# A two-layer graph network: bias set-up moved early, two projections and a first product moved in TensorE's order, 14 unread matmuls added

### Which function is being tuned?

```python
h = jnp.maximum(_layernorm(x, axis=-1), 0.0)
# layer 0
XW = jnp.einsum('bnf,fo->bno', h, W)
s_j = jnp.einsum('bnf,f->bn', XW, a_j)
s_i = jnp.einsum('bnf,f->bn', XW, a_i)
den = jnp.exp(s_i[:, :, None] + s_j[:, None, :] + bias_a[None, None, :])
num = jnp.einsum('bik,bkj->bij', A, den)
att = jnp.where(num != 0, den / jnp.where(num != 0, num, 1.0), 0.0)
x = x + jnp.einsum('bij,bjf->bif', A, jnp.einsum('bij,bjf->bif', att, XW)) + bias_W
# layer 1
h = jnp.maximum(_layernorm(x, axis=-1), 0.0)
graph_o = jnp.einsum('bnm,bmo->bno', adj, jnp.einsum('bnf,of->bno', h, W1)) + bias1
x = x + jnp.where(graph_o >= 0, graph_o, prelu_a[0] * graph_o)
```

### Which lines change?

Three things change. The second layer's bias is set up earlier on GpSimd and ScalarE, and ScalarE's copy of the column sums of batch 2 goes ahead of the negative part of batch 0. TensorE begins product 0 behind the first chunk of the row sums of batch 1 and 14 new matmuls whose result nothing reads; the other three chunks and the column sums of batch 1 come behind it. And both halves of Y of batch 0 come between the third and the fourth chunk of the row sums of batch 2.

```diff
@@ gpsimd
             variance1(0)
+            set_up_bias()
             e_parts(0)
...
             lower_part(0, 1)
-            set_up_bias()
             e_parts(2)
@@ scalar
             row_exponentials(1)
+            set_up_bias()
             column_exponentials(1)
             normalise(0, 0)
             upper_part(0, 0)
             copy_sum(1)
             normalise(0, 1)
             upper_part(0, 1)
             relu_centred(2)
             keep_turned(1)
             row_exponentials(2)
             relu_centred(3)
-            set_up_bias()
             copy_product(0, 0)
             copy_product(0, 1)
             column_exponentials(2)
+            copy_sum(2)
             negative(0, 0)
-            copy_sum(2)
             keep_turned(2)
@@ tensor
+            def keep_warm(n):
+                for i in range(n):
+                    mm(GT[:, i % 2, :], ones_sb[:], adj_hi[0][:, 0:HT, i % T, :], start=True, stop=True)
...
-            row_sums(1, range(0, 3))
-            column_sums(1)
+            row_sums(1, range(0, 1))
+            keep_warm(14)
             for h in range(2):
                 product(0, h, range(0, HT), (0,))
-            row_sums(1, range(3, CHUNKS))
+            row_sums(1, range(1, CHUNKS))
+            column_sums(1)
+            product(0, 0, range(0, HT), (1,))
             turn_sum(1)
-            product(0, 0, range(0, HT), (1,))
             weighted(1)
             spread_projection(1)
             product(0, 1, range(0, HT), (1,))
             for part in range(2):
                 for h in range(2):
                     product(0, h, range(HT, T), (part,))
 
-            row_sums(2)
+            row_sums(2, range(0, 3))
             pe.wait_ge(bias_ready, 3)
             project(0, 0)
+            project(0, 1)
+            row_sums(2, range(3, CHUNKS))
             column_sums(2)
             turn_sum(2)
             weighted(2)
             spread_projection(2)
-            project(0, 1)
             product_whole(1)
```

### What does the profiler show before the change?

The page is one execution under the profiler, slowest core; times in us unless marked ns, Lnnn a source line. Parts: engine busy times, 40 slices in busy tenths (PEclk is TensorE's granted clock), DMA queues, the critical chain, the costliest instruction groups (busy, mean ns, idle before and its releaser), DMA issues.

```text
span 141.7 us, 4530 instructions
## 1 busy us (share of the span) xinstructions
PE 120.0 (85%) x1611; PEld 80.9 (57%) x1624; DVE 115.7 (82%) x623; ACT 81.4 (57%) x219; POOL 92.6 (65%) x195
## 2 busy tenths in 40 slices
PE   0604591699998999999999999999999999999990
PEld 0404381357487744974597459745974596437880
DVE  2569799979987898599998999899989837995453
ACT  4164310694957813992499249924991468386160
POOL 0159615798987898789797899789978705450000
PEclk9999999999999599999999999999999999999999
DMA  4999999999989972999499989994999132103313
GB/s 141 409 435 430 419 421 406 429 412 426 411 290 352 421 305 44 400 409 421 136 377 396 421 301 359 392 434 164 370 412 421 69 148 105 47 0 148 141 39 120
DMA packets 7512, 42.44 MB, mean 300 GB/s; under 512 B 833, under 2 KB 1346, under 8 KB 3394
## 3 DMA queue, kind: packets, MB, share of 16 engines
q1 hardware_dynamic: 6624, 39.32, 70.3%
q10 hardware_dynamic: 866, 2.82, 5.0%
HBM read 37.95 MB, written 4.19 MB: 298 GB/s over the span
## 4 chain that ended last, share of the span: by engine, by line
PE 59%; DMA 18%; ACT 9%; POOL 4%; DVE 4%; issue 2%; SPq 1%; ACTq 0%; DVEq 0%; POOLq 0%
PE GT L784 34%; DMA adj_sb<-adj 15%; PE Y L819 9%; ACT r_sb L573 6%; PE Q L752 6%; PE R L741 3%; DMA x_sb<-x 3%; PE S L761 3%; POOL xb_sb L287 2%; PE S L771 2%; PE GT L799 1%; SPq L196 1%; DVE st_sb L375 1%; POOL rs_sb L246 1%; ACT h_sb L597 1%
## 5 line engine op out<-in xcount | busy, mean ns | idle before, releaser
L784 PE MATMUL GT<-adj_sb,hi_sb 128*128 128x512 bf16 x120 | 32.7, 406 | 1.0 <-ACT hi_sb L604 1.0
L784 PE MATMUL GT<-adj_sb,lo_sb 128*128 128x512 bf16 x120 | 30.8, 387 | 0.0
L597 ACT ACTIVATE h_sb<-x_sb,nb_sb,rs_sb 128x128 f32<-128x128 f32 x64 | 26.2, 481 | 7.6 <-POOL nb_sb L274 7.6
L384 DVE SCALAR_TENSOR_TENSOR prod_sb<-r_sb,WA 128x128 f32<-128x128 f32 x128 | 27.8, 281 | 1.6 <-ACT r_sb L573 1.6
L287 POOL TENSOR_TENSOR xb_sb<-x_sb,rows_sb 128x256 f32<-128x256 f32 x32 | 22.8, 734 | 3.5 <-DVE s_sb L399 2.2
L295 POOL TENSOR_TENSOR lo_sb<-h_sb,hi_sb 128x256 f16<-128x256 f32 x28 | 18.2, 673 | 9.9 <-ACT hi_sb L604 9.5
L741 PE MATMUL R<-e_sb,adj_sb 128*128 128x3 bf16 x512 | 15.3, 165 | 9.3 <-DMA adj_sb<-adj 5.4
L573 ACT ACTIVATE r_sb<-x_sb,nm_sb 128x128 f32<-128x128 f32 x64 | 19.5, 388 | 6.0 <-DVE nm_sb L378 5.4
L741 PEld LDWEIGHTS R<-e_sb,adj_sb 128*128 128x128 bf16 x512 | 14.4, 98 | 12.6 <-issue 7.1
L784 PEld LDWEIGHTS GT<-adj_sb,hi_sb 128*128 128x128 f16 x120 | 11.9, 100 | 16.5 <-issue 2.2
L784 PEld LDWEIGHTS GT<-adj_sb,lo_sb 128*128 128x128 f16 x120 | 11.6, 97 | 15.2 <-DVE lo_sb L463 0.3
(11 more groups left out here) (110 smaller groups left out, 155.4 us busy)
## 6 DMA issues: line engine op xcount, KB each, us to landing
adj_sb<-adj SPq DMA_DIRECT2D x32, 1024.0 KB, 11.6
x_sb<-x SPq DMA_DIRECT2D x8, 512.0 KB, 12.8
out<-out_sb ACTq DMA_DIRECT2D x5, 512.0 KB, 9.8
out<-out_sb SPq DMA_DIRECT2D x2, 512.0 KB, 2.6
out<-out_sb SPq DMA_DIRECT2D x1, 256.0 KB, 2.6
weights_sb<-weights ACTq DMA_DIRECT2D x1, 197.0 KB, 4.1
out<-out_sb SPq DMA_DIRECT2D x1, 128.0 KB, 1.9
out<-out_sb SPq DMA_DIRECT2D x2, 64.0 KB, 1.6
```

Source lines behind the costliest of these rows:

```text
L384: ins = stt(prod_sb[:, u, :], r1_sb[b % X_RING][:, u, :], ROOT / 2.0, WA[:, i, :], ALU.mult, ALU.mult, accum_out=dots_sb[:, i, u:u + 1])
L597: ins = run(h2_sb[:, u, :], x1_sb[b % X1_RING][:, u, :], ACT.Relu, scale=rs2_sb[s][:, u:u + 1], bias=nb2_sb[s][:, u:u + 1])
L784: ins = mm(GT[:, h, :], (hi_sb, lo_sb)[part][b % RING][:, c, :], adj_hi[b % ADJ_RING][:, HT * h:HT * (h + 1), c, :], start=(c == 0 and par ...
```

### How fast was the old version?

| what | before |
|---|---|
| time, median of 3 runs | 142.83 us (141.92 to 145.81) |
| profiled execution, its time | 143.55 us |
| its span | 141.7 us |
| TensorE matmul busy | 120.0 us (85%) |
| VectorE busy | 115.7 us (82%) |
| ScalarE busy | 81.4 us (57%) |
| GpSimd busy | 92.6 us (65%) |
| TensorE busy in 21 to 25 us | 0.80 of 4.00 us, DMA share 0.99 |
| TensorE busy in 39 to 42 us | 2.65 of 3.00 us, DMA share 0.81 |
| TensorE busy in 62 to 130 us | 67.23 of 68.00 us, DMA share 0.71 |
| granted clock in 25 to 42 us / 46 to 48 us | 1.00 / 0.50 |

### Did it help?

Run time went up by 3.3%.

The changed kernel took 147.84 us in the median (146.51 to 149.59, four runs), the kernel before 142.89 us. The ratio is 1.033, with a 95% interval of 1.025 to 1.042: about 4.9 us slower.

The account below looks back on a forecast made before the run. Adjacency transfers pace TensorE to about 41 us, then TensorE is nearly always busy. Gains of 1.6 at product 0 and at Y against 2.0 lost at the projection left product 1 about 0.9 later: 143.8 us, range 141.2 to 146.2.

Parts of the forecast that it names:

- The unread matmuls fill a gap: TensorE's gap ahead of product 0: 14 matmuls take 6.3 us, cost little; first eight take 2.0 instead of 3.6 us.
- The late column sums hold up ScalarE: Batch 1's sums end near 31.4 us, ScalarE's copy comes near 36.4, TensorE's spread projection loses 2.0 us.
- Product 1 starts 0.9 us later: Start of product 1 on TensorE: near 49.1 instead of 48.2 us, about 0.9 later, kept to the end.
- Taking Y's second half out of its slow place: Y of batch 0, ahead of product 1: gains the slow half, 1.9 instead of 1.05 us, and a 0.3 transfer wait.
- The rest to the end: From product 1 on: TensorE is nearly always busy, so what is late at product 1 stays late.
- The rivals: Chiefly that unread matmuls and denser order lower the granted clock behind them, near 0.5 at 36 to 40 us; no chance given.

### Why the prediction failed

The main cause of the measured 4.9 us is the place of batch 1's column sums. With them alone put back ahead of product 0 the kernel took 144.28 instead of 147.84 us, so 3.6 us hang on it: 2.1 to 2.5 us in runs with the same mean clock (spans of 142.1 to 142.5 against 144.6 us at 0.976), and the rest as more half clock in two of the changed kernel's runs. The halves of Y ahead of the last chunk cost 1.0 to 1.5 us more (143.28 us with those put back too, a step within the intervals; more clearly 144.62 against 143.07 us where TensorE's order of batch 1 was as before). Of the early bias no cost can be told (143.07 us with that and the earlier copy of batch 2's sums alone, ratio 1.001).

- *The unread matmuls fill a gap and bring product 0's first eight from 3.6 to 2.0 us.* Right: 14 took 5.87 us, estimated at 6.3, and the eight took 1.98. With only the unread matmuls left out the kernel took 148.07 and 148.66 us at a mean clock of 0.977, against 146.51 at 0.976 with them. With batch 1's column sums put back and Y as before, what is left of the gain shows only in the three of ten runs whose mean clock was as high as before (0.986 to 0.988): spans of 140.1 to 140.3 us, against 141.0 to 141.8 in the kernel before. The Trainium skill, "TensorE: Matmul & The Clock Gate", section "What's actually happening", says that the array clock has two levels, 1.2 GHz by default and 2.4 GHz once activity releases it. The trace agrees: 512 columns took 3.59 / 8 = 449 ns with idle time ahead and 1.98 / 8 = 248 ns behind the unread matmuls.
- *The late column sums hold up ScalarE, and through it TensorE's spread projection, by 2.0 us.* Right in each step, and the size near. The sums ended at 31.2 (estimated 31.4), ScalarE idled 3.87 us for them, its copy came at 35.98 (estimated 36.4), and TensorE waited 2.23 us and began the projection 1.64 us later than before. With that copy alone put ahead of relu of batch 2 the wait was gone, product 1 started at 48.04 instead of 50.51, and the kernel took 145.66 us. The Trainium skill, same page, section "Step-by-step: what each phase is for", says that matmuls stay in program order. The trace agrees: the second set of product 0's lower-part matmuls stood behind the projection until 36.50, though their input was made by 29.6 us.
- *Product 1 starts 0.9 us later, and this is kept to the end.* This step failed. It started 2.34 us later (50.51 against 48.17), then took 8.79 instead of 7.70 us to the work behind it, and there 3.43 us were lost. The sum priced all of TensorE's work behind the wait at full rate. In fact the granted clock fell to half at 36.6 us, after 2.2 us of idle time, and product 0's next twelve matmuls took 1.81 + 2.87 us instead of 1.07 + 1.97: 1.64 us, about the whole of what the unread matmuls had gained. It fell again from 50.3 to 53.7 us, under product 1, and its first eight took 3.44 instead of 2.35 us: another 1.09. These two terms, 2.7 us together, had no place in the sum, and they cover the 2.5 us between 0.9 and 3.43. That the idle time brought the clock down is not shown: with the sums ahead it fell at 33.3 us with no such wait.
- *Taking Y's second half out of its slow place gains 0.9 us.* Wrong. The half was slow (1.92 instead of 1.05 us) because the half clock of 45.6 to 49.0 us lay on it, and with Y gone from there the half clock lay on product 1. What the start of product 1 won (0.93 us of the 3.27 by which TensorE was late at batch 2's first row sums), its slower first eight lost again (1.09). Nor does an early Y start product 1 earlier. With TensorE's order of batch 1 as before, product 1 began at 47.08 us with both halves ahead of the chunk and at 46.83 with the second half in its old place: the half ahead makes the column sums of batch 2 and with them ScalarE's input for product 1 0.8 us later, and the old place lay in the time for which TensorE has to wait for that input. In the first of these two traces half clock also lasted from 45.6 to 52.4 us, and the first sixteen matmuls took 3.57 + 2.91 us.
- *The rest to the end.* The offset at the column sums of batch 3 does reach the end: 0.43 us there and 0.4 us of span with batch 1's column sums put back, 1.03 and 1.0 us with all of batch 1 as before. In the changed kernel it is 3.43 us there and 2.9 us of span in the run with a clock of 0.976. The two runs at 0.965 are 1.3 and 1.4 us longer and have 3.3 us more of half clock by their means; where it lies in them no trace shows. In the profiled execution 91.2 to 98.0 us was at half, with TensorE busy in all of it.

The rivals. That the unread matmuls are the cause of the loss is refuted: the kernel without them is no faster, and with them kept and the column sums put back 3.6 of the 4.9 us return. That they, or the denser order that comes with them, bring on a fall of the clock some microseconds later is not refuted. Three of the four traces with them have a half-clock stretch of 3.4 us that begins between 33 and 37 us, and the three traces with batch 1 in its old order have none ahead of 45 us. It doesn't follow from them alone, as with the copy put ahead of relu the clock held until 46.8 us, and then was at half until 53.6. What sets where and for how long it falls stays open. Nor did any run here separate the loss of the Y halves into their place ahead of the chunk, their absence behind the projection and the longer half clock.

### What carries over to other kernels?

Where every engine works in a fixed order, price a moved step by what its consumer has standing behind it: 0.64 us of column sums moved by 5 us made ScalarE idle 3.87 us ahead of a normalisation and a relu that did not need them, and a 0.15 us copy behind these stopped TensorE. A piece that was slow because the clock was low there did not give its slow part back when it was moved, as the low clock then lay on what took its place: half clock costs about 200 ns on each wide matmul (449 against 248 ns for 512 columns), and it cost Y's half 0.87 us. And before moving a piece ahead of a chain, look at whether its old place was time in which the engine has to wait for the end of that chain anyway.

### What did the runs show of the hardware?

- The granted clock fell while TensorE was recorded busy. With batch 1's column sums put back, TensorE was busy 1.71 of 2.00 us from 31 to 33 us and all of 33.0 to 34.0, with matmuls of 3 columns for the most part, and the clock was 0.83 in the mean from 33.0 to 33.5 us and 0.50 from 33.5 us on.
- Half-clock stretches in the traces ahead of 58 us lasted 3.4 us, but 6.8 us in two: those with both halves of Y moved and either only that part of TensorE's order changed or the turned copy ahead. The changed kernel and the one with only the sums put back have the moved halves too, and 3.4 us. These are single traces; the mean clock of one kernel's runs differs (0.971 to 0.988 in nine of the ten of the first of these).
- A stretch of 3.4 us cost about half its length whatever TensorE did in it. In the kernel before it was 1.5 us, on small work for the most part (0.27 us on the spread projection, 0.87 on Y, 0.38 on product 1); with the early bias alone 1.7 us, mostly on product 1 (0.29 on Y, 1.38 on product 1); in the changed kernel 1.5 us, all on product 1.
- The record of the granted clock reads 1.00 where rows ran at the slow rate: product 0's first eight took 3.60 us in the kernel before, against 1.97 us later on, and without the unread matmuls eight took 3.59 at 27.46 us and 3.39 at 40.61, both under a recorded 1.00. So the first slow rows of a kernel are found by their durations, not in that column.
